# Masked cross attention: one accumulator bank, three banks for the maximum pass, and another order of products on TensorE

### Which function is being tuned?

```python
def _L1_xattn_ref(query, key, value, mask, Wq, bq, Wk, bk, Wv, bv, Wo, bo):
    q = _split_heads(query @ Wq.T + bq)
    k = _split_heads(key @ Wk.T + bk)
    v = _split_heads(value @ Wv.T + bv)
    scores = jnp.einsum('bhqd,bhkd->bhqk', q, k) / jnp.sqrt(jnp.float32(DK))
    scores = jnp.where(mask, scores, jnp.float32(-1000000000.0))
    p = jax.nn.softmax(scores, axis=-1)
    out = jnp.einsum('bhqk,bhkd->bhqd', p, v)
    out = out.transpose(0, 2, 1, 3).reshape(query.shape[0], -1, D)
    return out @ Wo.T + bo
```

### What does the change do?

The running values of all heads are in bank 4, and the blocks of the maximum pass go around banks 5, 6 and 7. The turned result of `sel` takes a turn of its own in this ring, after the twelfth of the sixteen blocks that a head computes beside its main pass. A head's first value products wait for ScalarE's copy of the head before (`acc_copied`) instead of for VectorE's reading of the head before that. TensorE's order within a head changes: the blocks of the maximum pass come 1, 3, 1, 1, 1, 3, 1, 1, 1, 1, 2 between the score groups and value products, where they came 1, 1, 2 and so on; the value products of groups 0 and 1 come ahead of score group 3, those of 2 and 3 behind score group 5 with `sel` behind them. VectorE normalises behind twelve maxima instead of ten.

```diff
@@ -1240,8 +1240,8 @@
     m_blocks = S2 // 512
     n_m = QT * m_blocks
     M_AHEAD = 4
-    M_GROUP = 2
-    NORMALISE_AT = 4
+    ACC_BANK, M_BANK, M_BANKS = 4, 5, 3
+    SEL_TURN = n_m - M_AHEAD
     probs = k.probs[:, :, :, :].rearrange("p b (g c) q -> p (b g) c q", c=GROUP_CH)
     s = {n: k.sem("d_" + n) for n in (
         "scores", "exp", "pv", "q_staged", "v_staged", "m_scores", "m_read", "m_neg", "m_ops", "m_parts",
@@ -1262,15 +1262,19 @@
             body(it, False, False)
         body(H // 2 - 1, False, True)
 
-    def m_beside(it, b, g, last):
-
-        if g < groups - M_AHEAD // M_GROUP:
-            idx = M_AHEAD + M_GROUP * g
-            exists, head = not (last and b == 1), ((it, 1) if b == 0 else (it + 1, 0))
+    def m_bank(turn):
+        return M_BANK + turn % M_BANKS
+
+    def m_turn_of(idx):
+        return idx - M_AHEAD if idx >= M_AHEAD else SEL_TURN + 1 + idx
+
+    def m_beside(it, b, n0, n1, last):
+
+        if n1 <= n_m - M_AHEAD:
+            exists, head, idx0 = not (last and b == 1), ((it, 1) if b == 0 else (it + 1, 0)), M_AHEAD
         else:
-            idx = M_GROUP * g - (M_GROUP * groups - M_AHEAD)
-            exists, head = not last, (it + 1, b)
-        return [(head[0], head[1], idx + n) for n in range(M_GROUP)] if exists else []
+            exists, head, idx0 = not last, (it + 1, b), M_AHEAD - n_m
+        return [(head[0], head[1], idx0 + n) for n in range(n0, n1)] if exists else []
 
     with nc.Block() as block:
         @block.sync
@@ -1365,7 +1369,7 @@
 
             def copy_acc(h, b):
                 act.wait_ge(s["pv"], groups * h + groups)
-                sc.activation(k.acc_sb[:, b, :], k.ps[:, 4 + b, 0:S], ACT.Copy).then_inc(s["acc_copied"], 1)
+                sc.activation(k.acc_sb[:, b, :], k.ps[:, ACC_BANK, 0:S], ACT.Copy).then_inc(s["acc_copied"], 1)
 
             m_rows(0, 0)
             pairs_of_heads(act, body)
@@ -1394,9 +1398,12 @@
                     pe.wait_ge(qm_in[b], 16 * it)
                 if idx % 4 == 0:
                     pe.wait_ge(k_in[b][quarter], 16 * K_LOADS1 * (it + 1))
-                if not (begin and b == 0 and idx < 2):
-                    pe.wait_ge(s["m_read"], n_m * h + idx - 1)
-                o = k.ps[:, 6 + idx % 2, :]
+                bank_before = {0: -2, 1: -1, 2: -3, 3: 0, 4: 2, 5: 3, 6: 1}.get(idx, idx - M_BANKS)
+                if idx == 2 and not begin and not (first and b == 0):
+                    pe.wait_ge(s["o_read"], h - 2)
+                elif not (begin and b == 0 and idx < 3):
+                    pe.wait_ge(s["m_read"], n_m * h + bank_before + 1)
+                o = k.ps[:, m_bank(m_turn_of(idx)), :]
                 key0 = (blk % (m_blocks // 2)) * 512
                 last = t.matmul(o, k.q_m[0:MAXROW, b, q * P:(q + 1) * P],
                                 k.k_st[0:MAXROW, 2 * b + blk // (m_blocks // 2), key0:key0 + 512], start=True, stop=not masked)
@@ -1442,16 +1449,19 @@
                 if g == 0:
                     pe.wait_ge(s["v_staged"], h + 1)
                     if not first:
-                        pe.wait_ge(s["o_read"], h - 1)
+                        pe.wait_ge(s["acc_copied"], h)
                 for m in range(GROUP_CH):
-                    last = t.matmul(k.ps[32 * m:32 * m + 32, 4 + b, 0:S], k.v_st[:, b, GROUP_CH * g + m, :], probs[:, g, m, :],
+                    last = t.matmul(k.ps[32 * m:32 * m + 32, ACC_BANK, 0:S], k.v_st[:, b, GROUP_CH * g + m, :], probs[:, g, m, :],
                                     start=(g == 0), stop=(g == groups - 1))
                 last.then_inc(s["pv"], 1)
 
-            def sel(h, b):
+            def sel(h, b, m_read, o_read):
                 pe.wait_ge(s["acc_copied"], h + 1)
+                pe.wait_ge(s["m_read"], m_read)
+                if o_read is not None:
+                    pe.wait_ge(s["o_read"], o_read)
                 for q in range(QT):
-                    last = t.matmul(k.ps[:, 4 + b, S + 32 * q:S + 32 * (q + 1)], k.acc_sb[:, b, q * P:(q + 1) * P],
+                    last = t.matmul(k.ps[:, m_bank(SEL_TURN), 32 * q:32 * (q + 1)], k.acc_sb[:, b, q * P:(q + 1) * P],
                                     k.quad_sum[:, :], start=True, stop=True)
                 last.then_inc(s["sel"], 1)
 
@@ -1476,39 +1486,52 @@
                     for b in range(2):
                         h = 2 * it + b
                         behind = not (first and b == 0)
-                        for g in range(0, groups, 2):
-                            m_now = m_beside(it, b, g, last) + m_beside(it, b, g + 1, last)
-
-                            def m_some(n0, n1):
-                                for x in m_now[n0:n1]:
-                                    m_scores(*x, masked, False)
-
-                            if g == 0:
-                                if behind:
-                                    pv(h - 1, 1 - b, groups - 2, first)
-                                    pv(h - 1, 1 - b, groups - 1, first)
-                                m_some(0, 1)
-                                qk(it, b, 0, masked, first)
-                                m_some(1, 2)
-                                qk(it, b, 1, masked, first)
-                                m_some(2, 4)
+                        before = behind and not (first and b == 1)
+
+                        def m_some(n0, n1):
+                            for x in m_beside(it, b, n0, n1, last):
+                                m_scores(*x, masked, first)
+
+                        if behind:
+                            pv(h - 1, 1 - b, groups - 2, not before)
+                            pv(h - 1, 1 - b, groups - 1, not before)
+                        m_some(0, 1)
+                        qk(it, b, 0, masked, first)
+                        m_some(1, 4)
+                        qk(it, b, 1, masked, first)
+                        m_some(4, 5)
+                        qk(it, b, 2, masked, first)
+                        m_some(5, 6)
+                        pv(h, b, 0, not behind)
+                        pv(h, b, 1, not behind)
+                        m_some(6, 7)
+                        qk(it, b, 3, masked, first)
+                        m_some(7, 10)
+                        qk(it, b, 4, masked, first)
+                        m_some(10, 11)
+                        qk(it, b, 5, masked, first)
+                        m_some(11, 12)
+                        pv(h, b, 2, not behind)
+                        pv(h, b, 3, not behind)
+                        if behind:
+                            if last and b == 1:
+                                sel(h - 1, 1 - b, n_m * H, H - 2)
                             else:
-                                qk(it, b, g, masked, first)
-                                m_some(0, 1)
-                                qk(it, b, g + 1, masked, first)
-                                m_some(1, 2)
-                                if g == 2 and behind:
-                                    sel(h - 1, 1 - b)
-                                pv(h, b, g - 2, first)
-                                pv(h, b, g - 1, first)
-                                m_some(2, 4)
+                                sel(h - 1, 1 - b, n_m * (h + 1) + n_m - 2, None)
+                        m_some(12, 13)
+                        qk(it, b, 6, masked, first)
+                        m_some(13, 14)
+                        qk(it, b, 7, masked, first)
+                        m_some(14, 16)
+                        pv(h, b, 4, not behind)
+                        pv(h, b, 5, not behind)
                         if not (last and b == 1):
                             m_turn(*((it, 1) if b == 0 else (it + 1, 0)))
 
                 pairs_of_heads(pe, body)
                 for g in range(groups - 2, groups):
                     pv(H - 1, 1, g, False)
-                sel(H - 1, 1)
+                sel(H - 1, 1, n_m * H, H - 1)
 
             masked = pe.value_load(k.masked_i[0:1, 0:1], min_val=0, max_val=1)
             with pe.If(masked):
@@ -1524,14 +1547,14 @@
             def m_read(h, b, idx):
                 blk, q = divmod(idx, QT)
                 dve.wait_ge(s["m_scores"], n_m * h + idx + 1)
-                v.tensor_reduce(k.m_blk[:, b, q, blk:blk + 1], k.ps[:, 6 + idx % 2, :], AX.X, ALU.max).then_inc(s["m_read"], 1)
+                v.tensor_reduce(k.m_blk[:, b, q, blk:blk + 1], k.ps[:, m_bank(m_turn_of(idx)), :], AX.X, ALU.max).then_inc(s["m_read"], 1)
 
             def m_all(h, b):
                 dve.wait_ge(s["m_read"], n_m * h + n_m)
                 v.tensor_reduce(k.m_neg[:, b], k.m_blk[:, b], AX.X, ALU.max, negate=True).then_inc(s["m_neg"], 1)
 
             def normalise(h, b):
-                o = k.ps[:, 4 + b, S:S + 32 * QT].rearrange("p (q n) -> p q n", q=QT)
+                o = k.ps[:, m_bank(SEL_TURN), 0:32 * QT].rearrange("p (q n) -> p q n", q=QT)
                 dve.wait_ge(s["sel"], h + 1)
```

(16 more changed lines are left out.)

### What does the profiler show before the change?

The page is one execution under the profiler, slowest core; times in us unless marked ns, Lnnn a source line. Parts: engine busy times, 40 slices in busy tenths (PEclk is TensorE's granted clock), DMA queues, the critical chain, the costliest instruction groups (busy, mean ns, idle before and its releaser), DMA issues. The chain is left out here.

```text
span 792.8 us, 14266 instructions
## 1 busy us (share of the span) xinstructions
PE 627.3 (79%) x4872; PEld 379.8 (48%) x4872; DVE 422.4 (53%) x921; ACT 464.4 (59%) x558; POOL 72.2 (9%) x148
## 2 busy tenths in 40 slices
PE   2687687887888764794489999999998699856898
PEld 1343344434444432572334545454554477644786
DVE  6555632232231335765488787878784326445543
ACT  3796969999999933570136666666666136303010
POOL 3010200001001030000011111111110200000000
PEclk9998989999999986797569999999999799979799
DMA  4886854384343132000702222222220640000000
GB/s 129 221 231 205 251 167 128 109 254 143 100 140 93 40 94 52 0 2 2 275 24 76 76 71 74 71 76 71 74 73 4 216 142 2 1 0 1 0 1 14
DMA packets 52695, 73.41 MB, mean 93 GB/s; under 512 B 10866, under 2 KB 29618, under 8 KB 52658
## 3 DMA queue, kind: packets, MB, share of 16 engines
q1 hardware_dynamic: 51890, 72.19, 31.2%
q10 hardware_dynamic: 768, 0.73, 0.3%
HBM read 58.89 MB, written 12.85 MB: 90 GB/s over the span
## 5 line engine op out<-in xcount | busy, mean ns | idle before, releaser
L1527 DVE TENSOR_REDUCE sb_m_blk<-ps 128x1 f32<-128x512 f32 x256 | 164.8, 686 | 40.4 <-PE ps L1401 40.2
L1355 ACT ACTIVATE sb_probs<-ps 128x1024 f32<-128x1024 f32 x128 | 125.7, 1030 | 61.3 <-PE ps L1431 61.2
L644 ACT ACTIVATE sb_probs<-ps 128x1024 f32<-128x1024 f32 x128 | 124.0, 1016 | 23.0 <-PE ps L690 20.5
L648 ACT ACTIVATE sb_probs<-sb_probs,sb_neg_cap,sb_cap 128x4096 f32<-128x4096 f32 x32 | 121.6, 3801 | 1.1
L707 PE MATMUL ps<-sb_probs,sb_v_st 128*32 128x256 f32 x1024 | 78.0, 403 | 38.3 <-ACT sb_probs L648 38.3
L1401 PE MATMUL ps<-sb_k_st,sb_q_m 96*128 96x512 bf16 x256 | 94.4, 401 | 8.9 <-DVE sb_m_blk L1527 3.3
L1431 PE MATMUL ps<-sb_q_st,sb_k_st 115*128 115x256 bf16 x512 | 78.1, 276 | 5.2 <-ACT sb_probs L1355 5.2
L690 PE MATMUL ps<-sb_q_st,sb_k_st 112*128 112x256 bf16 x512 | 76.2, 284 | 5.3 <-DMA sb_k_st<-k_parts_l 4.2
L690 PEld LDWEIGHTS ps<-sb_q_st,sb_k_st 112*128 112x128 bf16 x512 | 46.3, 101 | 49.2 <-ACT sb_probs L644 23.4
L1447 PE MATMUL ps<-sb_probs,sb_v_st 128*32 128x256 f32 x1024 | 69.1, 385 | 0.0
L1431 PEld LDWEIGHTS ps<-sb_q_st,sb_k_st 115*128 115x128 bf16 x512 | 48.2, 98 | 30.1 <-ACT sb_probs L1355 9.2
(11 more groups left out here) (254 smaller groups left out, 817.6 us busy)
## 6 DMA issues: line engine op xcount, KB each, us to landing
sb_k_st<-k_parts_l SPq DMA_DIRECT2D x223, 64.0 KB, 2.0
sb_k_st<-k_parts_l SPq DMA_DIRECT2D x93, 128.0 KB, 3.1
k_parts_l<-sb_v_proj SPq DMA_DIRECT2D x24, 256.0 KB
k_parts_l<-sb_early SPq DMA_DIRECT2D x48, 128.0 KB
sb_v_proj<-ctxT_blocks SPq DMA_DIRECT2D x8, 512.0 KB, 8.8
sb_early<-ctxT SPq DMA_DIRECT2D x8, 512.0 KB, 4.3
sb_v_rows<-ctx_by_pair SPq DMA_DIRECT2D x7, 512.0 KB, 4.8
sb_k_st<-k_parts_l SPq DMA_DIRECT2D x64, 32.0 KB, 1.7
```

The lines of the kernel that those rows point to most:

```text
L644: a.activation(probs[:, j % 2, 4 * g:4 * g + 4, :], scores_bank(g), ACT.Tanh).then_inc(s["tanh"], 1)
L648: a.activation(probs[:, j % 2], probs[:, j % 2], ACT.Exp, bias=k.neg_cap[:, 0:1], scale=k.cap[:, 0:1]).then_inc(s["exp"], 1)
L1355: sc.activation(probs[:, g], scores_bank(g), ACT.Exp).then_inc(s["exp"], 1)
L1527: v.tensor_reduce(k.m_blk[:, b, q, blk:blk + 1], k.ps[:, 6 + idx % 2, :], AX.X, ALU.max).then_inc(s["m_read"], 1)
```

### How long did it take before?

| | |
|---|---|
| median of 3 runs | 793.84 us (793.72 to 795.38) |
| profiled execution, its time and span | 794.62 us, 792.8 us |
| busy PE, DVE, ACT, POOL | 627.3, 422.4, 464.4, 72.2 us |
| L1527 DVE maxima x256 | 164.8 us busy, idle before them 40.4 us, of it 40.2 until TensorE's L1401 |
| L1355 ACT exponentials x128 | 125.7 us busy, idle before them 61.3 us, of it 61.2 until L1431 |
| L1401, L1431, L1447 PE matmuls (maximum pass, scores, values) | 94.4, 78.1, 69.1 us busy |
| row sums and turn of the result (L1454), one head | 4 matmuls, 0.53 us |
| granted TensorE clock, 450 to 619 us | 1.00 in each stretch of 13 us |
| 541 to 554 us: PE, DVE, ACT busy | 12.27, 10.49, 8.35 of 13.00 us |

### What was expected?

TensorE, with the least slack, was taken to bound the stage, it and VectorE waiting for each other across two banks; 0.85 us less a head over some 15 heads gave 13 us, so 781.0 us, range 776.5 to 788.0.

### Did it help?

The kernel now needs 2.4% less time.

The changed kernel took 775.17 us (median of 4 runs, 772.39 to 776.85), the kernel before 793.78 us beside it: a ratio of 0.9756, 95% interval 0.9737 to 0.9776. It is faster by 18.6 us, where 13 were forecast, and it lies 1.3 us under the range.

The account below looks back on a forecast made before the run.

Parts of the forecast that it names:

- The direction and the mechanism: Attention heads: faster (chance 0.92), as a third bank and new order cut TensorE's waits for VectorE and ScalarE.
- the size of what comes back: Time between maxima turns: 13.26 us a head falls to 12.3 to 12.5, 0.85 less, over some 15 heads: 13 us.
- a new wait of 0.1 to 0.3 us for the single accumulator: Value products of a head: ScalarE's copy should be done by then, with perhaps 0.1 to 0.3 us waiting for the second exponential.
- the time that VectorE and TensorE themselves need in a head: Own work in a 13.26 us head: TensorE 11.9 us, VectorE 11.8 us or a little less.
- That the two banks gave VectorE too little time: Maximum pass: TensorE waits for banks VectorE has not read, 0.22 us about once in each of four double groups.
- The rival of 801 us: Single accumulator: copy, exponential and value products chain, a new 1.3 us wait for each of 16 heads; slower, chance 0.04.
- four waits for VectorE in a head: Maximum pass before the change: TensorE waits 0.22 us for a bank about once in each of four double groups.
- That the TensorE clock would stay full in the stage: Attention stage: the TensorE clock is full before the change and was expected to stay so.

### Why was the prediction wrong?

The direction and the mechanism were right: TensorE is the engine with the least slack in this stage, it lost time at two banks and at an exponential, and a third bank with a new order gives that time back. The step that failed is the size of what comes back. The prediction set a head at 12.3 to 12.5 us after the change, 0.85 us less, and multiplied that by 15 heads; measured are 13.25 us before and 11.92 us after, 1.33 us less, and 19.2 us from the first head's turn to the last. The two terms behind that figure that were too large are a new wait of 0.1 to 0.3 us for the single accumulator, where none was measured on TensorE's products, and the time that VectorE and TensorE themselves need in a head.

**The main cause.** In the kernel before, TensorE waited about 1.4 us in every 13.25 us head: about 0.3 us at each of three blocks of the maximum pass, whose bank VectorE had not read yet, and 0.5 us ahead of the fourth score group, whose bank waited for ScalarE's exponential. From its timeline (start us, us, instruction, idle before):

```profile
428.43 0.60 PE L1431 MATMUL ps<-sb_q_st,sb_k_st 115*128 115x256 bf16 x4
429.25 0.38 PE L1401 MATMUL ps<-sb_k_st,sb_q_m 96*128 96x512 bf16 x1 [0.22 <-DVE sb_m_blk L1527]
...
438.55 0.38 PE L1401 MATMUL ps<-sb_k_st,sb_q_m 96*128 96x512 bf16 x1
439.26 0.61 PE L1431 MATMUL ps<-sb_q_st,sb_k_st 115*128 115x256 bf16 x4 [0.34 <-ACT sb_probs L1355]
```

The change took 1.33 us out of a head. Taken apart on the chip:

- With one accumulator and three banks alone, in the order of before, a head took 12.61 us: 0.64 us less. The kernel took 784.74 us beside 795.58 us for the kernel before.
- Moving the value products of groups 0 and 1 ahead of the fourth score group took another 0.37 us (12.24 us a head, 779.61 us): 1.00 us of products now stand where TensorE waited for the exponential.
- The rest of the new order took the last 0.32 us, to 11.92 us. By the timelines some 0.2 us of it come from one more block of the maximum pass ahead of the third score group, which had started 0.62 to 0.71 us after two blocks that need 0.44; no run takes this rest apart.
- The new order with two banks in the maximum pass and two accumulators was slower than before, 800.34 us beside 795.58 us and 13.71 us a head: the third block of each row of three lost 0.7 us.

**That the two banks gave VectorE too little time** was argued from the trace of the kernel before and is shown: with maxima over half the columns, 422 instead of 686 ns, and nothing else changed, that kernel fell to a head of 12.70 us and to 784.08 us beside 795.58 us. Three banks and one accumulator alone gave a head of 12.61 us.

**That one accumulator would cost a new wait of 0.1 to 0.3 us** is a term that was wrong. The prediction named two costs, the wait for ScalarE's copy and that for the second exponential. From the timeline of the changed kernel:

```profile
470.52 0.38 ACT L1372 ACTIVATE sb_acc_sb<-ps 128x256 f32<-128x256 f32 x1
...
470.78 1.95 ACT L1359 ACTIVATE sb_probs<-ps 128x1024 f32<-128x1024 f32 x2
...
471.54 1.07 PE L1454 MATMUL ps<-sb_probs,sb_v_st 128*32 128x256 f32 x16
471.86 0.27 PEld L1454 LDWEIGHTS ps<-sb_probs,sb_v_st 128*32 128x32 f32 x8 [0.17 <-ACT sb_probs L1359]
```

The copy starts at 470.52 and takes 0.38 us; the value products start at 471.54, 0.6 us after its end. The second exponential ends about 471.8, and the second half of the weights is loaded from 471.86 on, a wait of 0.17 us in the load that the first half's products cover: the next product starts 1.00 us after 471.54, as elsewhere. The rival of 801 us, in which the chain of copy, exponential and value products costs 1.3 us in each head, did not occur for the same reason.

**That both engines need about 12 us,** 11.9 for TensorE and 11.8 or a little less for VectorE, was too much, and the forecast stayed 0.4 to 0.6 us above it. The sum for TensorE took the value products at the 1.07 us of their rows; from start to start they take 1.00 us, and 11.6 us is what TensorE's own work adds up to (16 blocks at 0.215 us, 8 groups at 0.44, 4 value products at 1.00, 0.6 for row sums and turn). For VectorE the changed kernel shows this (bounds in us; busy us of PE, PEld, DVE, ACT and POOL, granted clock, DMA share, GB/s):

```profile
456.00:468.00 12.00, 12.00 (x127) 6.71 (x122) 10.52 (x20) 8.44 (x11) 1.81 (x6) 1.00 0.31 83
```

VectorE is busy 10.52 of 12.00 us, about a head, so that it has more than 1 us to spare where the sum left almost none. With its maxima over half the columns, the changed kernel's head went only from 11.92 to 11.79 us.

The waits were taken wrongly too. Idle time in brackets counts from the modelled end of the instruction before. At 429.25 us the kernel before shows 0.22 us idle, but the block starts 0.82 us after a score group that needs 0.44, so 0.38 us were lost there, and 0.3 us at most of the others; ahead of the fourth score group the bracket has 0.34 us and the starts 0.5. The prediction counted four waits for VectorE in a head, and there are three. After the change 11.92 us is 0.4 us above TensorE's own work of 11.6, in small gaps like the 0.09 us ahead of each double group of value products.

**Outside the intervals between heads** the prediction had nothing. The first head's maximum pass took 13.00 instead of 14.34 us with the third bank, and 0.7 and 2.2 us were lost from the last head's turn on, so that 17.7 us are left between the two profiled executions.

**That the TensorE clock would stay full in the stage** held: 1.00 in the stretch from 456 to 468 us, the upper of its two levels. Behind the stage it did not stay as it was. The stretches ahead of and with 64 products behind the attention, in the changed kernel:

```profile
604.00:611.80 7.80, 2.19 (x7) 1.06 (x5) 4.90 (x19) 0.00 (x0) 0.57 (x3) 0.50 1.08 354
611.80:628.40 16.60, 16.57 (x65) 14.15 (x66) 3.50 (x8) 4.94 (x11) 0.00 (x0) 0.84 0.66 209
```

The same of the kernel before:

```profile
624.00:631.40 7.40, 1.77 (x6) 0.81 (x5) 4.90 (x19) 0.00 (x0) 0.56 (x3) 0.73 1.00 333
631.40:647.10 15.70, 15.68 (x65) 13.57 (x66) 3.50 (x8) 5.03 (x11) 0.00 (x0) 0.90 0.77 243
```

The granted clock was 0.50 instead of 0.73 ahead of these products and 0.84 instead of 0.90 in them, so that they took 16.62 instead of 15.64 us, with the same idle time of TensorE ahead of them. This is 1.0 of the 2.2 us that were lost behind the stage. Why the clock came back later was not tried. The stretch from the last row sums to the end is 174.6 us before and 176.8 us after, and 175.2 to 177.1 us in the other six traces.

### What carries over to other kernels?

Where two engines hand blocks over in a ring of banks and the quicker one has other work in between, add up the loss of a round from the starts of the instructions, not from the brackets, and take the ring at least as deep as the longest burst of the producer: three blocks in a row on two banks were slower than no change. That depth is not always enough. The kernel before had bursts of two on two banks and still waited three times in a head, as VectorE needs 686 ns for a block of which TensorE makes two in 0.44 us, and a third bank in the same order took 0.64 us off a head. The second accumulator bank can be given up for that, if the copy out of the first ends before the next head's products come up in program order; that is read from the copy's end and the start of the products that it would hold up. A bank gained on one engine's wait can lengthen the wait for another (0.2 us a head here), so look for the next releaser and put finished work in front of it.

### What did the runs show that was not expected?

- Shortening the maxima in the changed kernel took 8.1 us from it (11.1 us between the two profiled executions), of which the 14 intervals from the second turn on have 2 us. The first maximum pass ran alone, and TensorE waited there for VectorE at most of the last ten blocks: it took 10.26 instead of 13.29 us with the shorter maxima. Another 3.4 us came ahead of its first block, where the edit does nothing.
- TensorE ran at half its full clock, the lower of its two levels, at the start of the first head, before (granted 0.50 from 407 to 412 us) and after (0.50 in both traces), with score groups of 1.06 us instead of 0.60. With the shorter maxima in the changed kernel the clock was 1.00 from 400 us on, behind a stretch in which TensorE was busy 9.05 of 10 us (390 to 400 us) instead of 6.83 (the stage lies 3.4 us earlier there); the score groups took 0.61 us from the start, and that head 10.78 us instead of 13.54. The clock rose at other times in other traces, and what moved it was not tried.
- A wait that a weight load shows need not cost anything: 0.17 us of idle load ahead of the second half of the value products left their 1.00 us from start to start unchanged.
- The Trainium skill (PSUM — Partial Sum Buffer, "PSUM bank collisions raise a hardware error") holds that TensorE's writing and another engine's reading at the same time must be in different banks or different quarters of the partitions. No run here shows it. A block of 512 float32 in 128 partitions fills its bank, so by this rule the third block cost a whole bank, and the second accumulator had to go.
